# Multiplying the identity by itself into a free PSUM bank where the plan leaves TensorE idle

### What does this kernel compute?

```python
x = layernorm(x + L0_attn(x))   # selective scan: 256 channels, 32 states
x = layernorm(x + L0_ffn(x))    # gate/up/down, hidden 704, integer weights minus 128, scaled
x = layernorm(x + L1_attn(x))   # in-projection, conv of 4 taps, scan: 512 channels, 16 states, gate, out-projection
x = layernorm(x + L1_ffn(x))    # rmsnorm, causal attention (16 heads of 128), then rmsnorm and
                                # a mixture of 16 experts (6 per token) plus a shared expert
```

### Which lines change?

Where the plan starts a TensorE stage more than 0.9 us after TensorE's last one ended, the kernel first emits a number of float32 products, 128 columns wide, of the identity with itself. Their number is 0.65 of the planned idle time divided by 0.3 us, rounded down. They are written to the first PSUM bank, of 0 to 4, that the plan has free since before the idle time began, after a wait for that bank's last reader. Nothing reads them: the bank's next user starts its own sum. The condition `clock[engine]` leaves out the time before TensorE's first stage. The plan itself, and the instructions of the other engines, are the same in both kernels.

```diff
@@ class Idle
-    load = load_x = dbc = project_dt = ... = nothing
+    keep_busy = load = load_x = dbc = project_dt = ... = nothing
@@ ahead of weave
+IDLE_FROM, IDLE_SHARE, IDLE_STEP = 0.9, 0.65, 0.3
@@ def weave(p)
         if p.engine == engine:
+            if clock[engine] and start - clock[engine] > IDLE_FROM:
+                free = [b for b in range(5) if busy_until.get(b, start) <= clock[engine]]
+                p.keep_busy(start - clock[engine], free)
             stage.run()
@@ class Tensor(Idle)
+            def keep_busy(self, idle, free):
+
+                if free:
+                    if free[0] in self.free:
+                        self.e.wait_value(*self.free[free[0]])
+                    for _ in range(int(IDLE_SHARE * idle / IDLE_STEP)):
+                        self.matmul(shared[free[0]][:, 0:P], ident[:, :], ident[:, :], start=True, stop=True)
```

More of the change, by code:

```diff
@@ L172, in nothing @@
         pass
-    load = load_x = dbc = project_dt = softplus_abs = softplus_x = softplus_log = softplus_sum = delta_x = chore = nothing
+    keep_busy = load = load_x = dbc = project_dt = softplus_abs = softplus_x = softplus_log = softplus_sum = delta_x = chore = nothing
     fetch = decay = drive = scan = weigh = carry = add_up = skip0 = skip1 = nothing
```

### Where does the old version spend its time?

How to read it: one execution, slowest core, us unless ns; L and a number is a source line. 1 busy time by engine, 2 the same in 40 slices (tenths; PEclk the granted TensorE clock), 3 DMA queues, 4 the chain that set the end, 5 groups by cost and what they waited for, 6 DMA issues and landing times. The chain is left out here.

```text
span 1302.0 us, 16989 instructions
## 1 busy us (share of the span) xinstructions
PE 1112.7 (85%) x5224; PEld 873.5 (67%) x5224; DVE 970.8 (75%) x1749; ACT 624.2 (48%) x1641; POOL 639.4 (49%) x521
## 2 busy tenths in 40 slices
PE   4656356498896789979999998999999999999897
PEld 2445234376685678757777887787878877777686
DVE  4998999899999999999898367889544444444433
ACT  5554655466776443567765115666441133333210
POOL 3878587785796898478875114667100000000000
PEclk9978777699898899989999999999999999999899
DMA  3575343254365574437765353655336432331263
GB/s 105 145 236 169 127 124 129 82 161 115 123 193 176 183 220 145 130 109 216 201 191 172 95 172 118 205 180 183 109 130 197 159 124 91 110 109 61 86 200 103
DMA packets 105435, 191.55 MB, mean 147 GB/s; under 512 B 11648, under 2 KB 42368, under 8 KB 105088
## 3 DMA queue, kind: packets, MB, share of 16 engines
q1 hardware_dynamic: 91520, 177.42, 44.0%
q10 hardware_dynamic: 13824, 13.05, 3.1%
HBM read 176.33 MB, written 14.09 MB: 146 GB/s over the span
## 5 line engine op out<-in xcount | busy, mean ns | idle before, releaser
L2032 DVE TENSOR_TENSOR_SCAN scan_banks<-scan_banks,h_end,drive 128x256 f32<-128x256 f32 x480 | 336.1, 740 | 7.8 <-ACT scan_banks L1768 4.3
L2395 POOL TENSOR_TENSOR sum<-sum,state 128x512 f32<-128x512 f32 x174 | 223.8, 1286 | 54.6 <-DVE state L2044 51.0
L2351 POOL TENSOR_TENSOR drive<-w1T,bc_rows 128x512 f32<-128x512 f32 x128 | 163.3, 1281 | 59.5 <-DVE scan_banks L2032 40.8
L2398 POOL TENSOR_TENSOR stats_b<-stats_b,neg_half 128x2 f32<-128x2 f32 x12 | 8.3, 694 | 375.0 <-DVE stats_b L2196 202.5
L2351 POOL TENSOR_TENSOR drive<-w0T,bc_rows 128x512 f32<-128x512 f32 x128 | 165.0, 1297 | 43.4 <-DVE scan_banks L2032 28.9
L2204 DVE TENSOR_REDUCE soft<-score_banks 128x1 f32<-128x128 f32 (+5 forms) x124 | 91.6, 740 | 96.6 <-PE score_banks L1628 96.0
L2044 DVE TENSOR_TENSOR state<-scan_banks,bc_rows 128x512 f32<-128x512 f32 x240 | 161.2, 676 | 0.5
L1626 PE MATMUL score_banks<-kv,qT 128*128 128x512 f32 (+3 forms) x368 | 138.2, 489 | 0.0
L1940 ACT ACTIVATE probs<-score_banks,soft 128x128 f32<-128x128 f32 (+5 forms) x124 | 90.8, 734 | 96.4 <-DVE soft L2204 93.4
L1476 PE MATMUL score_banks<-state,ident 128*128 128x256 f32 x256 | 86.7, 487 | 56.1 <-DVE state L2044 34.2
L1454 PE MATMUL work_bank<-hT,streamed_w 128*128 128x256 f32 x504 | 122.7, 385 | 1.0 <-ACT probsT L1951 0.5
(11 more groups left out here) (214 smaller groups left out, 2111.3 us busy)
## 6 DMA issues: line engine op xcount, KB each, us to landing
bc_rows<-bc_rows SPq DMA_DIRECT2D x256, 256.0 KB, 3.5
streamed_w<-in_w_head SPq DMA_DIRECT2D x64, 384.0 KB, 5.0
expert_w<-in_w_moe SPq DMA_DIRECT2D x52, 384.0 KB, 3.9
kv_past<-kv ACTq DMA_DIRECT2D x48, 256.0 KB, 4.0
kv<-in_w_moe SPq DMA_DIRECT2D x32, 384.0 KB, 3.9
kv<-kv_past SPq DMA_DIRECT2D x16, 768.0 KB, 4.8
kv<-kv_past SPq DMA_DIRECT2D x16, 512.0 KB, 5.3
streamed_w<-in_w_moe SPq DMA_DIRECT2D x16, 384.0 KB, 3.5
```

The costliest lines, as they stand in the source:

```text
L2032: done = e.engine.tensor_tensor_scan(states, decays, drive[g % len(drive)][:, i, 0:size], h_end[layer][:, n, kt:kt + 1], ALU.mult, ALU.add)
L2351: self.tt(drive[g % len(drive)][:, :, 0:size], w_of(layer, c)[:, PAIR * half:PAIR * (half + 1), 0:size], rows_of(g, c, 0), ALU.mult).then_ ...
L2395: self.tt(to, so_far, slot_of(c, layer, k), ALU.add).then_inc(added, 1)
```

### How fast was the old version?

| what | value |
|---|---|
| median of 3 executions | 1304.69 us (1304.28 to 1306.47) |
| the profiled execution, its own time | 1303.27 us |
| its span, first to last instruction | 1302.0 us |
| mean granted TensorE clock | 0.936 |
| TensorE (PE) busy | 1112.7 us, 85% of the span, 5224 MATMUL records |
| VectorE (DVE) busy | 970.8 us, 75% |
| GpSimd (POOL) busy | 639.4 us, 49% |
| ScalarE (ACT) busy | 624.2 us, 48% |

### What happened to the run time?

Run time went down by 0.59%.

The changed kernel takes 1296.26 us in the median of 5 executions (1295.85 to 1300.27), the kernel before beside it 1304.73. The ratio is 0.9941 with a 95% interval of 0.9927 to 0.9955, that is 6 to 10 us less. The same kernel came out at 0.9943 (0.9920 to 0.9965) when it was measured again with other experiments. The profiled execution took 1295.85 us, its span is 1294.5 us.

The account below looks back on a forecast made before the run. DVE was taken to bound the first part, both engines nearly full from 260 to 700 us, PE after. Terms -7.0 - 1.0 - 0.9 + 1.9 = -7.0 us from 1303.27 gave 1296.3, as median 1297.7, said as 1298; range 1290 to 1307.

Parts of the forecast that it names:

- the first turn for attention: Sign: the turn that ends the idle stretch at 259.0 us comes 6 us sooner or more.
- Before 260 us, 7.0 us: Up to 260 us: DVE's waits behind slow PE work go, four in full and one by half, 7.0 us; ends 0 and 8.0.
- five waits: DVE's waits up to 260 us behind PE work at 1.2 GHz: 1.8, 1.9 (in-projection, by half), 1.3, 1.4 and 1.6 us.
- After 260 us, 1.9 us: After 260 us: 1.0 us at the reduction behind 558.8 to 569.0, and 0.9 us at the router near the end.
- the stretch at 558.8: From 558.8 to 569.0 us PE works at 0.50; the reduction behind waits 0.96 us for PE: 1.0 us gained.
- the last routing: Near 1221 to 1230 us: at the high clock level the router's chain through DVE starts 0.9 us sooner.
- The cost, 1.9 us: Products where the planned gap isn't on the chip: 0.7 us at 750.48, 1.2 us from 400 to 480; ends 0.7 and 7.5.
- The bank wait: Added products' wait for their bank's last reader: taken as nothing; bounds nothing and 1 us.
- The long gaps: Gaps of 8.1, 9.8 and 9.5 us planned: products end at about half; the clock may fall in the rest.
- the case of more: Rival: the long gaps stay warm too, another 1.0 + 6.0 us, less 1.2 of cost: 1289.8; chance 0.05.
- The lead carried to the end: Sign: the lead won by the turn at 259.0 us, 6 us or more, is still there at 700 us.
- estimate of 13.0 us: Whole kernel: the most the gain could be, estimated from the skill page's figure of under 1% and this span.

Follow-up runs that it names:

- e3_thin: The changed kernel with all added products in their places, but 16 columns wide in place of 128: 1305.07 us, 1.0013 to the kernel before.
- e7_false_gaps: The kernel before with only the 34 products ahead of `up` and the last `project_out` of chunk 0, where PE has no idle time: 1306.52 us, 1.0012.
- e9_combined: The changed kernel with share 1.0, products ahead of `up` only for group 0 of chunks 0 and 3, none before `project_out`, six further places: 1292.16 us, 0.9921.
- e1_only_early: The changed kernel with only the added products that the plan puts before 260 us: 1302.62 us, 0.9989 to the kernel before.
- e5_until_450: The changed kernel with added products only where the plan is before 450 us: 1302.15 us, 0.9977 to the kernel before.
- e8_again: The changed kernel, unaltered, measured and profiled a second time beside other experiments: 1297.04 us, 0.9943 to the kernel before.

### Why was the prediction right, step by step?

The forecast was 7.0 us less than the profiled execution and 1298; it came to 7.4 less (1303.27 to 1295.85) and 1296.26 in the median. The mechanism was the one named. Of its signs the clock came as said (0.93 up to 260 us, 0.978 over all) and the lead was still there at 700 us; the first turn for attention came 4.1 us sooner, and not 6 or more. That the sum met is partly luck: the part before 260 us was 3 us too high, the part behind it, with the cost taken off, 3 us too low. Term by term:

- **Before 260 us, 7.0 us.** Measured 4.1, and 3.3 in the second trace. Of the five waits three went almost wholly and a fourth by 1.0 us of 1.8. The in-projection's, counted by half, was 2.3 us in one trace and 0.4 in the other. And the clock fell in a place where it had not in the trace before, ahead of `ffn_down`, which cost DVE a wait of 1.4 us (1.5 in the second trace). The prediction asked whether each old stretch at 1.2 GHz would go, and not where a new one would begin. Nor was one stretch at 1.00 with PE busy for 0.57 of it a measure for where the clock stays up: in e3_thin PE is busy for 0.81 of the first 260 us and the clock is 0.81.
- **After 260 us, 1.9 us, or nothing once the cost of 1.9 is taken off.** Measured 3.3 net of costs (4.3 in the second trace): the stretch at 558.8 gave its 1.0 us, the last routing 1.6 in place of 0.9, and 2 us from 410 to 560 were not in the sum. The stretches 422 to 426 and 487 to 491 us, short ones that the prediction did not price, went with the change in both traces, the lone fall at 801 in the first alone.
- **The cost, 1.9 us.** The three products at 745 us cost 0.66 us, as said (0.7). The 11 at `up` of chunk 0 and the 9 of chunk 3 were covered, as said; where the clock was down ahead of the 9 (e7_false_gaps) they cost 1.6 us, the prediction's "some 1 us". That the other 11 would cost 1.2 us was too high or was paid back; leaving out all 34 made nothing faster. Here the prediction took a product without a gap as a cost only, though it too holds the clock for the idle time behind it.
- **The bank wait** was put at nothing, and in the changed kernel it was: the 22 records at 410.83 follow their predecessor at once, and so do the others in the rows above. It is not always so: 2.66 us at 434.03 in e9_combined.
- **The long gaps** stay half empty, as said: 4.85 us of products in the gap of x_proj, then 3.65 us idle, and the clock down behind it (0.50 from 139.7 on). Filling them further gave some 2 us (0.9957 to 0.9939, 0.9941 to 0.9923), if anything, of the 8 that the case of more had.
- **The lead carried to the end**, which the prediction named as a sign (still there at 700 us) and gave no reason for: true of the change in both traces, false of its early part alone (e1_only_early). This is the step that was right by the company it had.
- **A reading.** Slice 17 of PE, from which on the prediction has it nearly full, shows 7 tenths; PE is at 8 or 9 from slice 18 on. Nothing in the sum hangs on it.

The Trainium skill's page "TensorE: Matmul & The Clock Gate" puts the penalty of the clock's ramp under 1% of a typical kernel's span in its section "What's actually happening", not in the one that the prediction names. It says this of the ramp at a kernel's start. The prediction's estimate of 13.0 us took it as a bound on what the falls of the clock in the middle of a kernel cost, which the page does not say. No run here tests such a bound; the best version is 10 to 11 us faster than the kernel before.

### What carries over to other kernels?

Where TensorE idles beside a busier engine, what it costs shows up as that engine's waits behind products at 1.2 GHz; sum those waits, not the clock's shortfall (9.9 us of waits against 82 here, and 7.4 gained). How much of each gap to fill is open: the full share was some 2 us better than 0.65 twice, each time within the intervals. Where a plan's gap does not exist, look whether a real one follows before calling the products a loss. Measure such a change as a whole: halves of it gave a fifth and a quarter of the gain. And before laying a single wait to a cause, look at a second trace of the same kernel: the wait behind the in-projection was 2.3 us in one and 0.4 in the other.

### What was not expected of the hardware?

The same instruction stream with 16 columns in place of 128 left the granted clock at 0.81 up to 260 us with PE shown busy for 211 us; with 128 columns it was 0.93 with 188 us. The busy time of the page doesn't tell the two apart, the clock row does. Executions of one kernel lay 6 us and more apart on one chip, and the stretches at 1.2 GHz lay in other places from kernel to kernel even where the instructions up to there were the same (e5_until_450 and e8_again have the same instructions up to 450 us of the plan, and `down` of chunk 0, group 4, at 453.24 us before, starts 2.3 and 5.3 us sooner in them).
